# One image in the last group, value rows through HBM, constants ahead, experts' weights behind the last expansion: an image tower with attention and experts

## The chip, the cores and the metric

One core of one Trainium2 chip. The metric is device microseconds of one execution of the whole program. Three runs of the kernel before gave 909.96, 911.93 and 912.16 us; the median is 911.93.

## The reference

64 images of 3 x 96 x 96 are cut into 36 patches each (tokens), which makes 2304 rows of 256 channels. They pass an embedding, one attention layer (16 heads, a window), a layer norm, a second layer of causal attention with rotated queries and keys, and a layer of 8 experts of which each token takes the best two. A last layer norm ends it. All values are float32.

```python
h = patches @ W.T + b + pos                                  # 64 x 36 x 256
h = layernorm(h + attn0(h))                                  # scores within an image only
n = rmsnorm(h) ; q, k, v = n @ wq, n @ wk, n @ wv ; q, k = rope(q), rope(k)
x = h + softmax(causal(q k / 4)) v @ wo
n = rmsnorm(x) ; weights = top2(softmax(n @ router_w))
moe = sum_e weights[e] * (silu(n @ w_gate[e]) * (n @ w_up[e])) @ w_down[e]
out = layernorm(h + (x + moe))
```

## The kernel before

**Groups and steps.** Three images make a group of 108 rows, so there are 22 groups, and the last one holds a single image; its two other places are filled with copies of the first images and their results are not used. A group passes six stages, each in a step of its own, and in every step up to six groups are at work, each in another stage. The steps 0 to 5 are written out, 6 to 19 are a loop (`Fori`, two steps a turn), and 20 to 26 are written out again: there the last groups drain, with less and less work in a step. Every engine has its own list of instructions in `body(s, par, step)`, in an order written out by hand; `live(step, lag)` says whether a stage exists in a step. Waits are counters (`wait_ge`) on semaphores.

**One attention layer.** Layer 0 is `l == 0` in the code, the causal layer `l == 1`. TensorE makes the queries, keys and values (`project`, `project_v`). From step 3 on `project_v`, `project_out` and the embedding work on a high and a low part of both factors (`split_product`, L765 to L767, three products); ScalarE makes the high part, GpSimd the remainder (`low_x`, `low_o`, on L359 and L363, and `pat_low` on L412), and TensorE waits for the remainder. The weights are split in the same way once, in step 1: five by ScalarE on L562 and five remainders by GpSimd on L409. VectorE folds `ln1` into two weights in step 1 (L653, L654).

`scores` multiplies for each image of the group apart and adds up in PSUM (12 products, which the trace shows as 24 instructions, L813). For layer 1, VectorE adds the causal mask (L690) and takes the maximum (L695), GpSimd subtracts it (L378) and ScalarE takes the exponential (L473). `transpose_p` (L821) and `values` (L831) follow. For the values each group's rows are laid out anew: `spread_v` copies the value rows of each image three times, into 36 partitions each, nine DMAs from SBUF to SBUF on SyncE's queue (L300). GpSimd's `expand_v` (L352) then masks them by head. `values` so makes the results of every row with the keys of all three images; `first_image` on ScalarE (L484) and two instructions of VectorE (L637, `select`) pick the own image's, and `transpose_o` (L838) and `project_out` follow.

**Norm and routing.** VectorE adds the residual (`xr`), the pair norm is made by short VectorE instructions on two columns, of which `pair_m` (L628) is the last, and ScalarE makes `hb` from it (L511), which TensorE transposes (L779). Later stages make `h2` (L708), the router's logits, ranks and slots, and GpSimd scatters two copies of each row of `h2` to their expert's rows in HBM (L387, indirect DMAs). `h2` has two buffers; L708 waits for the scatter of the group two before it.

**Loading.** `attention_sp` issues the first patch tiles, the patch weights and half of the constants on SyncE's queue, the other half goes through ScalarE's. The first and the second expert's weights are brought in by GpSimd's queue in eight pieces of 672 KB, spread over steps 20 to 24, at the end of GpSimd's list of each step (L421), with a 129 KB store of zeros behind them (L426).

**Experts.** 43 tiles of 128 rows go through gate, up and down products (three products each, L1294 to L1296). GpSimd splits the next expert's weights (L1069, L1071) and loads them whole (2688 KB). ScalarE scales the result (`copy_y`, L1152) into `rr` or `hc`; SyncE stores it by tile (L1035). GpSimd fetches it back (`fetch`, L1099) and places its rows by token with an indirect DMA (`place`, L1112).

**The end.** GpSimd reads two results per token back in 9 batches (L1132), in a ring of five. TensorE adds them to the residual in PSUM by an identity (L1363); its first adds, of the residual, need no read rows. VectorE makes the statistics (L1258, L1261) and refines the inverse root (L1263 to L1276), ScalarE writes the rows (L1170) and SyncE stores them.

Of the kernel before, what the change touches and what calls it, by code (L numbers as in the profile page):

```python
# [24 lines left out]
IPG = 3  # L25
ROWS = IPG * SEQ
# [3 lines left out]
KT = DIM // 128  # L30
PT_TILES = PATCH_DIM // 128
# [26 lines left out]
PIECES = 4  # L58
PIECE = EXPERT_COLS // PIECES
WEIGHT_PIECES = {}  # L60
for i, at in enumerate((0, 1, 2, 2, 3, 3, 4, 4)):
    WEIGHT_PIECES.setdefault(LOOP_END + at, []).append((i // PIECES, i % PIECES))
assert PIECE * PIECES == EXPERT_COLS


def program(nc, patches, tok_w, tok_b, pos, a_wqk, a_wv, a_wo, b_wqk, b_wv, b_wo, ln1, ln2, router,
# [9 lines left out]
    yk = nc.dram_tensor("token_rows_out", [2 * TOKENS, DIM], f32, kind="Internal").ap()  # L76
    residual = nc.dram_tensor("residual", [GROUPS * ROWS, DIM], f32, kind="Internal").ap()

    ctx = ExitStack()
    with ctx:  # L80
# [30 lines left out]
        names = ("x_t", "xt", "qk", "v", "qm", "kx", "vs", "vrep", "vx", "s", "mx", "z", "e", "ri",  # L111
# [35 lines left out]
        y_in = [sem(f"y_in{i}") for i in range(3)]  # L147
# [72 lines left out]
        def early(*free):  # L220
            n = 1
            for f in free:
# [35 lines left out]
        late_consts = [(wo[0], a_wo), (win[0:ROWS], window), (wqk[1], b_wqk), (wv[1], b_wv), (ln1c[:], ln1),  # L258
                       (cosT, rope_cos), (sinT, rope_sin), (hm4b, headmask4b), (rotm, rotate), (wo[1], b_wo), (cau[0:ROWS], causal),
                       (ln2w[0:ROWS], ln2), (routw, router), (rb[:], region_base),  # L260
# [4 lines left out]
        def steps(eng, body):  # L265

            for s in range(PEEL):
                if s == 1:
                    eng.wait_ge(late_loaded, 16 * len(late_consts))
                body(s, s % 2, s)  # L270
# [9 lines left out]

        def live(step, lag):

            return step is None or lag <= step < GROUPS + lag
# [4 lines left out]
        def attention_sp(sp):  # L288
            sp.dma_start(pat[0], patches[:, 0:1].rearrange("p o (t r) -> p (o t) r", r=ROWS)).then_inc(pat_loaded[0], 16)
            sp.dma_start(tokw, tok_w).then_inc(tokw_loaded, 16)  # L290
            sp.dma_start(pat[1], patches[:, 1:2].rearrange("p o (t r) -> p (o t) r", r=ROWS)).then_inc(pat_loaded[1], 16)
            for dst, src in consts[0::2]:
                sp.dma_start(dst, src).then_inc(consts_loaded, 16)
            for dst, src in late_consts[0::2]:
                sp.dma_start(dst, src).then_inc(late_loaded, 16)

            def spread_v(l):
                for h in range(3):
                    for b in range(IPG):
                        sp.dma_start(vrep[l][SEQ * h:SEQ * (h + 1), b],  # L300
                                     vs[l][SEQ * b:SEQ * (b + 1)]).then_inc(AB[l]["vrep"], 16)

            def body(s, par, step):
# [8 lines left out]
                if live(step, 0):  # L312
# [3 lines left out]
                    spread_v(0)  # L316
                if live(step, 2):
# [4 lines left out]
                    spread_v(1)  # L322
# [8 lines left out]
        def attention_pool(pool):  # L331
# [14 lines left out]
            def expand_v(l, n):  # L346

                pool.wait_ge(AB[l]["vrep"], 144 * n)
# [1109 lines left out]
```

## Time and profile before

| | |
|---|---|
| median of three runs | 911.93 us |
| the profiled execution | 912.74 us |
| its span | 911.0 us |
| TensorE busy | 830.6 us, 91% |
| VectorE busy | 523.2 us, 57% |
| ScalarE busy | 349.9 us, 38% |
| GpSimd busy | 533.5 us, 59% |
| DMA | 88.23 MB, 97 GB/s over the span |
| chain that ended last | TensorE 79%, SyncE's queue 5%, DMA 4%, VectorE 3%, GpSimd 3% |

The span is what lies between the first and the last instruction of the profile; the execution's own time is 1.7 us longer. The chain that ended last is followed back from the last instruction, at each step to what released it. Busy shares are means over stages of different kinds: start (0 to some 70 us), loop (to some 400), drain of the last groups (to some 510), experts (to 876), and tail. A clock of 1.00 is TensorE's upper level, 2.4 GHz, and 0.50 the lower one, 1.2 GHz.

### The profile page before, as it was taken

To read this page: it belongs to the slowest core of one execution; us is meant where nothing else is said; L and a number is where in the kernel's file an instruction comes from. 1 tells how busy PE (TensorE), PEld (TensorE's weight loads), DVE (VectorE), ACT (ScalarE), POOL (GpSimd) and SP (SyncE) were. 2 spreads that over 40 slices of the span, in tenths; PEclk is the share of its full clock that TensorE was granted. 3 is DMA by queue.
4 is the path that set the end of the run, shared out by engine and by line. 5 is a ranking of instruction groups with operands and counts; after the bars stand their busy time and mean duration, and the time that the engine had idled before them with its cause. 6 is when DMAs were issued, how large, how long until landed. Compare 5 with 4: busy or idle time off the path is not lost.

```text
span 911.0 us, 20636 instructions
## 1 busy us (share of the span) xinstructions
PE 830.6 (91%) x6131; PEld 753.8 (83%) x6132; DVE 523.2 (57%) x1435; ACT 349.9 (38%) x942; POOL 533.5 (59%) x510
## 2 busy tenths in 40 slices
PE   5779999999999999999763599999999999999986
PEld 4668998999989999998653499999999999999952
DVE  1456667777677776775654554545545554545527
ACT  1434565656656566654444211111121111112115
POOL 2354565666665766655565698644647377784151
PEclk8889999999999999999895699999999999999998
DMA  6111222222222222212253634314140134443137
GB/s 206 44 46 52 57 76 66 67 66 78 66 72 65 67 78 61 76 51 84 71 175 103 200 145 156 145 39 150 35 153 26 35 126 156 138 152 93 58 92 248
DMA packets 61654, 88.23 MB, mean 97 GB/s; under 512 B 19477, under 2 KB 49482, under 8 KB 60852
## 3 DMA queue, kind: packets, MB, share of 16 engines
q1 hardware_dynamic: 47904, 41.26, 16.1%
q0 software_dynamic: 11216, 45.02, 14.6%
q10 hardware_dynamic: 2500, 1.52, 0.6%
q8 instruction: 17, 0.28, 0.1%
q14 instruction: 17, 0.14, 0.1%
HBM read 51.27 MB, written 22.80 MB: 81 GB/s over the span
## 4 chain that ended last, share of the span: by engine, by line
PE 79%; SPq 5%; issue 5%; DMA 4%; DVE 3%; POOL 3%; ACT 1%; ACTq 0%; POOLq 0%; DVEq 0%
PE L L788 7%; PE X L1294 5%; PE Y L813 4%; PE X L1295 4%; PE X L1296 4%; SPq L300 4%; PE L L1296 4%; PE L L1295 4%; PE L L1294 4%; PE X L813 4%; PE L L1318 4%; PE L L765 4%; PE Y L1295 3%; PE Y L1294 3%; PE Y L1296 3%
## 5 line engine op out<-in xcount | busy, mean ns | idle before, releaser
L1224 DVE CAST act_high<-L 128x512 fp32r<-128x512 f32 x86 | 53.7, 624 | 167.0 <-PE L L1318 167.0
L1069 POOL TENSOR_TENSOR w_high<-raw,nil 128x5376 fp32r<-128x5376 f32 x7 | 64.0, 9148 | 76.3 <-PE L L1296 76.3
L363 POOL TENSOR_TENSOR ot_low<-work,ot_high 128x216 fp32r<-128x216 f32 x44 | 24.9, 566 | 126.5 <-ACT ot_high L493 126.5
L1294 PE MATMUL L<-w_high,act_high 128*128 x301 | 92.0, 306 | 0.0
L352 POOL TENSOR_TENSOR work<-work 108x768 f32<-108x768 f32 x44 | 69.2, 1574 | 37.5 <-DMA work<-work 36.3
L1296 PE MATMUL L<-w_high,act_low 128*128 x301 | 85.4, 284 | 0.0
L788 PE MATMUL L<-work 128*128 128x108 f32 x616 | 81.1, 285 | 4.4 <-ACT xt_high L463 3.0
L1295 PE MATMUL L<-w_low,act_high 128*128 x301 | 85.0, 283 | 0.0
L1071 POOL TENSOR_TENSOR w_low<-raw,w_high 128x5376 fp32r<-128x5376 f32 x7 | 82.8, 11824 | 0.5
L788 PEld LDWEIGHTS L<-work 128*128 128x128 f32 x616 | 75.5, 199 | 8.6 <-ACT xt_high L463 6.2
L1145 ACT ACTIVATE sg<-Y 128x384 f32<-128x384 f32 x43 | 21.1, 491 | 148.4 <-PE Y L1296 148.4
L1294 PE MATMUL X<-w_high,xhigh 128*128 x172 | 68.8, 400 | 1.3 <-DVE xlow L1226 1.2
L1295 PE MATMUL X<-w_low,xhigh 128*128 x172 | 68.3, 397 | 0.0
L1296 PE MATMUL X<-w_high,xlow 128*128 x172 | 67.9, 395 | 0.0
L1145 ACT ACTIVATE sg<-X 128x512 f32<-128x512 f32 x43 | 25.8, 599 | 96.6 <-PE X L1296 96.6
L1294 PE MATMUL Y<-w_high,xhigh 128*128 x172 | 61.5, 358 | 0.0
L1295 PE MATMUL Y<-w_low,xhigh 128*128 x172 | 58.2, 338 | 0.0
L1296 PE MATMUL Y<-w_high,xlow 128*128 x172 | 58.0, 337 | 0.0
L1294 PEld LDWEIGHTS L<-w_high,act_high 128*128 128x128 f32 x301 | 57.6, 191 | 0.1
L1295 PEld LDWEIGHTS L<-w_low,act_high 128*128 128x128 f32 x301 | 57.6, 191 | 0.0
L1296 PEld LDWEIGHTS L<-w_high,act_low 128*128 128x128 f32 x301 | 57.3, 190 | 0.0
L1112 POOL DMA_INDIRECT token_rows_out<-yt,cidx x42 | 43.1, 1026 | 22.2 <-issue 10.9
(229 smaller groups left out, 2396.4 us busy)
## 6 DMA issues: line engine op xcount, KB each, us to landing
raw<-in_expert_w POOLq DMA_DIRECT2D x6, 2688.0 KB, 9.1
work<-work SPq DMA_DIRECT2D x396, 36.0 KB
work<-in_patches SPq DMA_DIRECT2D x22, 324.0 KB, 3.1
xa<-expert_rows_in SPq DMA_DIRECT2D x43, 128.0 KB, 2.1
raw<-in_expert_w POOLq DMA_DIRECT2D x8, 672.0 KB, 5.9
yt<-expert_rows_out POOLq DMA_DIRECT2D x42, 128.0 KB, 2.4
raw<-token_rows_out POOLq DMA_DIRECT2D x18, 256.0 KB, 4.6
expert_rows_out<-rr SPq DMA_DIRECT2D x22, 128.0 KB, 1.7
```

The lines of the kernel that those rows point to most:

```text
L300: sp.dma_start(vrep[l][SEQ * h:SEQ * (h + 1), b], vs[l][SEQ * b:SEQ * (b + 1)]).then_inc(AB[l]["vrep"], 16)
L352: P.tensor_tensor(vx[l][0:ROWS].rearrange("p b (h d) -> p b h d", d=VW)[:, :, :, 0:HD], vrep[l][0:ROWS].rearrange("p b (h d) -> p b h d", ...
L788: last = T.matmul(qk_bank[:, j * ROWS:(j + 1) * ROWS], wqk[l][:, t, j * 128:(j + 1) * 128], xt[l][:, t, 0:ROWS], start=t == 0, stop=t == K ...
L813: last = T.matmul(ps[0:ROWS, r, t * 144:(t + 1) * 144], qm[l][64 * r:64 * r + 64, t, b], keys[64 * r:64 * r + 64, :, SEQ * b:SEQ * (b + 1) ...
L1069: P.tensor_tensor(h, raw[e % RAW][:], nil[:].to_broadcast([128, EXPERT_COLS]), ALU.add).then_inc(high_part, 1)
L1071: P.tensor_tensor(l, raw[e % RAW][:], h, ALU.subtract).then_inc(experts_ready, 1)
L1112: P.indirect_dma_start(yk, bass.IndirectOffsetOnAxis(cidx[i][:, 0:1], 0), src, None, bounds_check=2 * TOKENS - 1, oob_is_err=False)\
L1145: A.activation(sgb[h][:], S[h][:, 0, 0:HALF[h]], ACT.Silu).then_inc(sg[h], 1)
L1224: V.tensor_copy(high, src).then_inc(high_done, 1)
L1294: T.matmul(ps, x[0], w_high, start=start, stop=False)
L1295: T.matmul(ps, x[0], w_low, start=False, stop=False)
L1296: return T.matmul(ps, x[1], w_high, start=False, stop=stop)
```

## The change

Eight parts:

- `images(step, lag)` is 1 for the last group and 3 otherwise. `scores`, `values`, `select` and `transpose_o` take it: for the last group there is one score product instead of three, values of one image, and no selection.
- `spread_v` stores the group's value rows to HBM with one DMA, waits until they have landed, and reads them back with three DMAs, one for each third of the partitions. ScalarE's value buffer is free when the store has landed.
- The patch weights go first on ScalarE's queue. SyncE issues its half of the constants, waits for all constants, and issues the second patch tile and eight late weights only then. All other late constants go through ScalarE's queue.
- The first two weights (patches, layer 0's values) are split in step 0, the other three in step 1.
- VectorE folds `ln1` behind the sum of the embedding and the positions in step 1.
- The first two experts are loaded with one DMA each, both in step 24, on GpSimd's queue right behind the last `expand_v(1)`.
- The last two expert tiles are placed straight from `rr` and `hc` instead of the last one alone.
- `refine` has five instructions per batch; the sum of variance and epsilon is merged into the first of them.

```diff
+        late_weights = [(wo[0], a_wo), (wqk[1], b_wqk), (wv[1], b_wv), (cosT, rope_cos), (sinT, rope_sin), (rotm, rotate),
+                        (wo[1], b_wo), (ln2w[0:ROWS], ln2)]
...
+        def images(step, lag):
+            return LAST_ROWS // SEQ if step == GROUPS - 1 + lag else IPG
...
             sp.dma_start(pat[0], patches[:, 0:1].rearrange("p o (t r) -> p (o t) r", r=ROWS)).then_inc(pat_loaded[0], 16)
-            sp.dma_start(tokw, tok_w).then_inc(tokw_loaded, 16)
-            sp.dma_start(pat[1], patches[:, 1:2].rearrange("p o (t r) -> p (o t) r", r=ROWS)).then_inc(pat_loaded[1], 16)
             for dst, src in consts[0::2]:
                 sp.dma_start(dst, src).then_inc(consts_loaded, 16)
-            for dst, src in late_consts[0::2]:
+            sp.wait_ge(consts_loaded, 16 * len(consts))
+            sp.dma_start(pat[1], patches[:, 1:2].rearrange("p o (t r) -> p (o t) r", r=ROWS)).then_inc(pat_loaded[1], 16)
+            for dst, src in late_weights:
                 sp.dma_start(dst, src).then_inc(late_loaded, 16)
...
-            def spread_v(l):
+            def spread_v(l, n, images):
+                sp.dma_start(value_rows[l][0:images * SEQ], vs[l][0:images * SEQ]).then_inc(AB[l]["v_out"], 16)
+                sp.wait_ge(AB[l]["v_out"], 16 * n)
                 for h in range(3):
-                    for b in range(IPG):
-                        sp.dma_start(vrep[l][SEQ * h:SEQ * (h + 1), b],
-                                     vs[l][SEQ * b:SEQ * (b + 1)]).then_inc(AB[l]["vrep"], 16)
+                    sp.dma_start(vrep[l][SEQ * h:SEQ * (h + 1), 0:images],
+                                 value_rows[l][0:images * SEQ].rearrange("(b k) d -> k b d", k=SEQ)).then_inc(AB[l]["vrep"], 16)
...
+            def low_weights(first, end):
+                for i in range(first, end):
+                    w, w_parts = to_split[i]
+                    pool.wait_ge(pat_high, i + 1)
+                    P.tensor_tensor(w_parts[1][:], w, w_parts[0][:], ALU.subtract).then_inc(pat_low, 1)
...
                 if live(step, 3):
                     expand_v(1, s - 2)
+                if step == GROUPS + 2:
+                    pool.wait_ge(AB[0]["v"], 3)
+                    pool.wait_ge(AB[1]["v"], 1)
+                    pool.wait_ge(AB[0]["y"], 2)
+                    pool.wait_ge(pat_low, len(to_split))
+                    for e in range(RAW):
+                        pool.dma_start(raw[e][:], expert_w[:, e]).then_inc(expert_loaded[e], 16)
                 if live(step, 0):
                     low_x(0, s + 1)
+                if step == 0:
+                    pool.wait_ge(tokw_loaded, 16)
+                    low_weights(0, 2)
...
                 if step == 1:
-                    pool.wait_ge(tokw_loaded, 16)
-                    for i, (w, w_parts) in enumerate(to_split):
-                        pool.wait_ge(pat_high, i + 1)
-                        P.tensor_tensor(w_parts[1][:], w, w_parts[0][:], ALU.subtract).then_inc(pat_low, 1)
+                    low_weights(2, len(to_split))
...
         def attention_act(act):
+            act.dma_start(tokw, tok_w).then_inc(tokw_loaded, 16)
             for dst, src in consts[1::2]:
                 act.dma_start(dst, src).then_inc(consts_loaded, 16)
-            for dst, src in late_consts[1::2]:
+            for dst, src in late_consts:
...
-                    for w, w_parts in to_split:
-                        A.activation(w_parts[0][:], w, ACT.Copy).then_inc(pat_high, 1)
+                for w, w_parts in {0: to_split[:2], 1: to_split[2:]}.get(step, ()):
+                    A.activation(w_parts[0][:], w, ACT.Copy).then_inc(pat_high, 1)
...
-                        for b in range(IPG):
+                        for b in range(images):
                             last = T.matmul(ps[0:ROWS, r, t * 144:(t + 1) * 144], qm[l][64 * r:64 * r + 64, t, b],
...
-                    if at == TILES - 1:
-                        pool.wait_ge(y_copied, TILES)
+                    if at is not None and at >= TILES - 2:
+                        pool.wait_ge(y_copied, at + 1)
                         src = yb[at % 2][:]
...
-                    V.tensor_scalar(ve[:, b], mvs[:, b, :, 1:2], LN_EPS, None, ALU.add).then_inc(refined, 1)
...
-                    V.tensor_tensor(t, y, y, ALU.mult).then_inc(refined, 1)
+                    V.scalar_tensor_tensor(u, mvs[:, b, :, 1:2], LN_EPS, y, ALU.add, ALU.mult).then_inc(refined, 1)
```

## Rows read from the trace of the kernel before

**Rows 1.** Stages: us, engines' busy time (instructions), clock, DMA share, GB/s.

```profile
200.00:400.00 200.00, 196.00 (x1798) 184.18 (x1797) 142.82 (x463) 120.67 (x362) 132.31 (x148) 1.00 0.25 68
```

**Rows 2.** Chain of waits, 0 to 70: start us, us, what.

```profile
5.02 7.88 DMA base_row<-in_base_rows
...
13.80 0.43 DVE xa L669
...
46.31 4.54 DVE pair_m L628
```

**Rows 3.** Waits of PE, 400 to 500: us, times, longest.

```profile
PE L L765 <- POOL xt_low L359: 5.4, 3, 3.2
```

**Rows 4.** Chain of waits, 860 to 911.

```profile
879.08 2.12 DMA token_rows_out<-rr,cidx
...
885.58 5.32 PE X L1363 x8
...
904.71 0.67 DVE stats L1258 x2
```

**Rows 5.** Timeline, 0 to 60: start, us, what, [idle before <- releaser].

```profile
6.92 5.14 PE L773 MATMUL L<-raw,work 128*108 128x256 f32 x12 [6.92 <-DMA raw<-in_tok_w]
...
24.93 0.41 DVE L653 TENSOR_SCALAR work<-work,ln1c 128x384 f32<-128x384 f32 x1
...
30.66 0.72 PE L821 MATMUL X<-ident,work 108*108 108x108 f32 x6
...
40.97 3.44 POOL L409 TENSOR_TENSOR tokw_low<-raw,tokw_high 128x1536 fp32r<-128x1536 f32 x1
```

**Rows 6.** Timeline, 451 to 472.

```profile
450.99 6.81 SPq L300 DMA_DIRECT2D work<-work  x9
...
461.37 1.49 POOL L352 TENSOR_TENSOR work<-work 108x768 f32<-108x768 f32 x1 [0.80 <-DMA work<-work]
```

**Rows 7.** Waits of PE, 20 to 100.

```profile
PE L L779 <- ACT hb L511: 2.6, 1, 2.6
```

**Rows 8.** Stretches of PE: us, busy (instructions), clock, DMA share, GB/s.

```profile
51.50:56.30 4.80, 4.77 (x25) 0.64 0.06 17
445.60:450.50 4.90, 4.81 (x22) 0.50 0.16 46
```

**Rows 9.** DMA issues, whole run: count, KB each, us to landing.

```profile
raw<-in_expert_w POOLq DMA_DIRECT2D x6, 2688.0 KB, 9.1
...
work<-in_patches SPq DMA_DIRECT2D x22, 324.0 KB, 3.1
...
expert_rows_out<-rr SPq DMA_DIRECT2D x22, 128.0 KB, 1.7
...
expert_rows_in<-zero POOLq DMA_DIRECT2D x7, 129.0 KB, 5.8
```

**Rows 10.** DMA issues, 100 to 200.

```profile
work<-work SPq DMA_DIRECT2D x96, 36.0 KB
```

**Rows 11.** Timeline, 470 to 525.

```profile
472.25 3.69 PE L813 MATMUL X<-work 64*108 64x144 f32 x24
...
473.56 0.19 POOL L371 TENSOR_TENSOR totb<-totb,cntb 108x8 bf16<-108x8 bf16 x1
...
478.95 1.15 POOL L378 TENSOR_TENSOR work<-work,mx 108x576 f32<-108x576 f32 x1
...
483.58 3.08 PE L831 MATMUL X<-work 108*108 108x153 f32 x12 [0.25 <-ACT work L478]
...
487.23 1.04 DVE L637 SCALAR_TENSOR_TENSOR work<-X,work 108x272 f32<-108x272 f32 x2 [2.78 <-ACT work L484]
...
495.07 0.47 DVE L708 SCALAR_TENSOR_TENSOR h<-rr,nrm,work 36x256 f32<-36x256 f32 x1
```

**Rows 12.** Timeline, 868 to 911.

```profile
875.51 0.47 ACT L1152 ACTIVATE rr<-L,dw 128x256 f32<-128x256 f32 x1 [3.63 <-PE L L1296]
...
879.63 3.60 PE L1363 MATMUL L<-raw,ident 128*128 128x512 f32 x8
```

More of the change, by code:

```diff
@@ L146, in program @@
         dw_loaded = [sem(f"dw_loaded{i}") for i in range(2)]
-        y_in = [sem(f"y_in{i}") for i in range(3)]
+        y_in = [sem("y_in")]
         spare_zeroed, base_loaded, rows_ready = (sem(n) for n in ("spare_zeroed", "base_loaded", "rows_ready"))
@@ L321, in body @@
                         sp.wait_ge(AB[1]["vx"], before_it)
-                    spread_v(1)
+                    spread_v(1, now, images(step, 2))
                 if live(step, 4):
@@ L628, in newton_pair, with select @@
                 V.tensor_scalar(pm[0:ROWS], r, mv[0:ROWS, 0:1], -1.0, ALU.mult, ALU.mult).then_inc(p_dve, 1)
-            def select(l, ps, n):
-                for b in (1, 2):
+            def select(l, ps, n, images):
+                for b in range(1, images):
                     if b == 1:
@@ L650, in body @@
                 nR = s - 3
-                if step == 1:
-                    for t in range(KT):
-                        V.tensor_scalar(wqk[1][:, t], wqk[1][:, t], ln1c[:, t:t + 1], None, ALU.mult).then_inc(ln_folded, 1)
-                        V.tensor_scalar(wv[1][:, t], wv[1][:, t], ln1c[:, t:t + 1], None, ALU.mult).then_inc(ln_folded, 1)
                 if live(step, 2):
@@ L669, in body @@
                     V.tensor_tensor(xa[par][0:ROWS], Lb[3][0:ROWS, 0:DIM], posb[0:ROWS], ALU.add).then_inc(x_ready, 1)
+                if step == 1:
+                    for t in range(KT):
+                        V.tensor_scalar(wqk[1][:, t], wqk[1][:, t], ln1c[:, t:t + 1], None, ALU.mult).then_inc(ln_folded, 1)
+                        V.tensor_scalar(wv[1][:, t], wv[1][:, t], ln1c[:, t:t + 1], None, ALU.mult).then_inc(ln_folded, 1)
                 if live(step, 2):
@@ L717, in body @@
                 if live(step, 1):
-                    select(0, Y, s)
+                    select(0, Y, s, images(step, 1))
                 if live(step, 2):
@@ L876, in body @@
                 if live(step, 3):
-                    scores(1, X, s - 2)
+                    scores(1, X, s - 2, images(step, 3))
                 if live(step, 0):
@@ L908, in body @@
                         pe.wait_ge(AB[0]["z"], s)
-                    values(0, Y, s)
+                    values(0, Y, s, images(step, 1))
                 if live(step, 4):
@@ L933, in body @@
                 if live(step, 3):
-                    values(1, X, s - 2)
+                    values(1, X, s - 2, images(step, 3))
                 if live(step, 1):
@@ L941, in body @@
                         pe.wait_ge(AB[0]["on"], s)
-                    scores(0, Y, s + 1)
+                    scores(0, Y, s + 1, images(step, 0))
                 if live(step, 4) and not draining(step):
```

94 lines of the change are left out of this document (44 added, 50 removed).

## Prediction

> **What bounds the kernel now.** Three views were read in this order. The stage table comes first: in the loop TensorE is busy 196.0 of 200 us at full clock [rows 1], so whatever leaves the other engines there is worth nothing, and the change has to earn its time in the start, the drain of the last groups, and the tail. The chain of waits of the start [rows 2] is to be read for its long pieces: a constant that lands at 12.90, although its DMA was issued at 5.02, and a VectorE instruction on two columns, `pair_m`, that takes 4.54 us. TensorE's waits in the drain come next: three stops, 5.4 us, for `xt_low` of GpSimd [rows 3]. The chain of the tail [rows 4] shows the last indirect store at 879.08, the first sums until 890.90, and then VectorE from batch to batch.
>
> The sums are made against the profiled execution, 912.74 us (span 911.0 and 1.7 around it); it is 0.8 above the median of the runs, 911.93.
>
> **Start.** The first embedding runs 6.92 to 12.06 [rows 5], yet its sum with the positions waits until 13.80 [rows 2], because VectorE first does four setup instructions on constants that land at 12.90. Ahead of them in the queues stood the second patch tile and late constants; these now come behind. I take the constants as landed by 11, the sum then follows the embedding at 12.1: -1.7. The patch weights move to ScalarE's queue, where they share the DMA engines with the other queue's weights; half a microsecond either way, and with it -0.9 to -2.3. ScalarE issues five DMAs more ahead of its first copy, which has to wait for TensorE anyway; uncovered they would be 5 x 0.75 at most. The late weights are issued only when SyncE has seen the constants; they are wanted from step 1, some 10 us later, and cost nothing unless they take that long.
>
> The folding of `ln1` moves behind that sum in step 1, and GpSimd's first two weight remainders move into step 0. The remainder of the patch weights takes 3.44 [rows 5]; the next has a third of the columns, some 1.2. `pair_m` shows what this does: it has VectorE operands in SBUF alone and stood still while GpSimd worked [rows 2]. GpSimd would now be busy from about 21.2 for 3.44 + 1.2, then the expansion of 1.5 [rows 6] and a remainder of 0.6, to 27.9. Four folds of 0.41 or less [rows 5] then end at 29.2; mask and exponential, about 1.1, let the transposes of P begin at 30.3. They began at 30.66 [rows 5], which would be 29.0. So +1.4, with 0 as the other end if the fold gets in between.
>
> That wait outlasted GpSimd's longest instruction there: 4.54 is over 3.44, and the 3.44 one had ended at 44.4, before 46.31. The Trainium skill (SBUF — State Buffer, section "SBUF: two separate sides") says that the shared port is held for one whole instruction. By that rule the fold would go in at about 25.9 and the +1.4 would go; this case's row is longer than one instruction, so the sum goes by the row.
>
> In step 1, three remainders are left for GpSimd instead of five: with 3.44 and 1.2 gone from the list it is free near 45.1, before `pair_m` asks at 46.31. The normalised rows then come as TensorE ends the projection, and its stop of 2.6 us for `hb` goes [rows 7]. What followed that stop ran at a granted clock of 0.64, 4.77 us of work [rows 8]; without the stop it is 4.77 x 0.64 = 3.1, -1.6 more. I take -4.2; the ends are -2.6 (no clock) and -4.3. Start in all: -1.7 + 1.4 - 4.2 = -4.5.
>
> **Value rows.** Nine issues on SyncE's queue take 6.81 us and the rows are used 10.4 us after the first issue (450.99 to 461.37, [rows 6]). Now: one store, then three reads. A store of 128 KB lands in 1.7, a read of 324 KB, which is what the three move together, in 3.1 [rows 9]; with two more issues of at most 0.75 it is 1.7 + 0.1 + 1.5 + 3.1 = 6.4, and 5 if issues cost half. So the rows come 4 us earlier. In the loop this hides behind TensorE. The queue is held 4 us by each instead of 6.8: 96 copies in 100 us [rows 10], 18 a step, make 18.75 us a step, so nothing is queued there longer than now.
>
> **Drain.** All three `xt_low` stops came of GpSimd standing at an expansion whose rows had not landed, with the remainder behind it: -5.4. After the longest, TensorE worked 4.81 us at clock 0.50, the lower level [rows 8]: at the upper one half of it, -2.4. (The other stops' clock, about 1 us, I leave out.) Ends: 0 and -9.
>
> In step 24 the scores of the last group take 3.69 for 24 instructions [rows 11]; one image leaves 8, 2.46 less; the maximum that the subtraction needs, some 1.5 behind the scores, then comes at 475.0 and is in time. GpSimd's subtraction began at 478.95, right behind the expansion of 1.5, which so stood until 477.45. With rows in time the expansion follows the group count (473.56 to 473.75, [rows 11]) and ends at 475.25. But then the two loads of experts' weights stand in front of the subtraction: two issues of 0.6, 1.2 in all, which before came behind it. It starts at 476.45: -2.5, where it could have been -3.7. The values, 3.08 for 12 instructions of 153 columns [rows 11], have 51; weight loads then set their pace, I take 0.175 each: -1.0 (0 to -2). Two selections, 1.04, go [rows 11].
>
> Against this stands a wait that is moved: the scatter of group 20 is issued behind the weights on the same GpSimd queue, and `h2` of the last group (495.07, [rows 11]) waits for that scatter, since it reuses its buffer. A 129 KB store behind a weight piece on that queue lands in 5.8, one of 128 KB on another in 1.7 [rows 9]: the queue keeps its order. A whole expert lands in 9.1 [rows 9], two of them in about 9.1 + 7.1 if the second only adds its moving; from 475.25 that is 491.5, the scatter 0.6 later, 492.1. `h2` would be ready at 495.07 - 2.5 - 1.0 - 1.0 = 490.6: +1.5. Ends: 0, and +5.5 if it is 18.2 and then a scatter of 2.7. ScalarE and GpSimd themselves need the two experts later than that. Drain: -5.4 - 2.4 - 2.5 - 1.0 - 1.0 + 1.5 = -10.8.
>
> **Tail.** The last two tiles are placed from where ScalarE leaves them. The last of these is ready at 875.98 [rows 12], its store was issued at 879.08 [rows 4]: -3.0 for the rows read back, which landed at 885.5. TensorE's own first eight adds end at 883.23 [rows 12], so that now both come together; it no longer stands before the next eight, which took 5.32 [rows 4] at half clock in part, against 3.60 for eight at full clock [rows 12]. The second batch is summed at 886.8 instead of 890.9: -4.1. From there VectorE took 13.8 us for seven batches (890.90 to 904.71, [rows 4]), 1.97 each; the merged refinement saves an independent instruction, 0.1 each. I count nothing for it, since each batch needs 512 KB from HBM there and writes 256 KB, and with the rest four microseconds shorter the reads may set the pace. Ends: -3.0 (all paced by DMA) and -5.0.
>
> **Sum.** -4.5 - 10.8 - 4.1 = -19.4, so 893.3 against 912.74, and 892.5 against the median.
>
> **The rivals.**
> 1. *The fold slips in.* If VectorE gets the port at the end of GpSimd's running instruction, the 1.4 go: 891.1. For it: other small VectorE instructions were not held up. Against: the 4.54. This is what the port rule of the Trainium skill named above would give. 0.14.
> 2. *The weights cost more.* Scatter at 18.2 + 2.7 behind the first issue, +4 on the forecast: 896.5. For it: the 9.1 is a landing from issue, and stores of other queues share the engines. 0.12.
> 3. *The read-back is no earlier.* If store and reads together take the 10.4 of today, the stops remain: drain -1 - 1 of the smaller products, +1.2 of the weights' issues and +1.5: nothing; 912.74 - 4.5 - 4.1, or 903.3 against the median. For it: no row shows rows read back right behind their store. Against: 1.7 and 3.1. 0.11.
> 4. *SyncE's queue becomes the bound: slower.* The queue now stands still until the store has landed. Two spreads and about 1.1 us of other issues have 18.75 us in a step; above 8.8 us each the loop stretches. At 9.8 (three issues of 0.75 and a store of 7.5) each of 14 loop steps grows by 2.0: 920 even with start and tail gained. It speaks for it that every step passes here, against it that a store has 1.7. 0.06.
> 5. *It does nothing:* the gains lie beside another chain, 912. Against it, the stops are TensorE's own. 0.03.
>
> **How the numbers follow.** Forecast 892.5 with 0.54, its own range 888 to 897. Within about 0.3% (2.7 us) a run of this kernel can't be told from no change. Cases 1 to 3 are faster too: 0.91 faster, 0.03 the same, 0.06 slower. The range goes from 886 (both clock terms, the selections and the refinement in full) to 901, which leaves out most of case 3 and case 4.
>
> **What would show it.** The sum with the positions near 12.1; `pair_m` below 0.5; no stop for `hb` or `xt_low`; expansions that don't wait for a DMA; a VectorE fold of over 1 us in step 1 (or not: rival 1); `h2` of the last group waiting for a scatter; no stop of TensorE before the first sums of rows. Wrong would be an expansion that still waits, or a loop step above 18.75.

## The result, and the profile after

The changed kernel took 889.26 us, the median of four runs (888.16 to 890.09), beside 912.04 for the kernel before: ratio 0.975, 95% interval 0.9727 to 0.9774. The profiled execution took 890.09 us with a span of 887.9, against 912.74 and 911.0. Between the two profiled executions 22.65 us went, where the sum of the forecast had 19.4.

The traces are compared by marks, places in the order of the work that both have. Each mark's shift against the kernel before is read off the start of the same instruction; what a stretch gave is the difference of two shifts. A transpose of normalised values is named by the step in which its values were made, and by the layer.

| mark | before | after | shift |
|---|---|---|---|
| first sum with the positions (`xa`) | 13.80 | 11.76 | -2.0 |
| `xa` of step 1 | 26.23 | 22.11 | -4.1 |
| P transposed, step 1 | 30.66 | 26.68 | -4.0 |
| normalised values transposed, first layer, step 2 | 61.12 | 51.54 | -9.6 |
| the same, first layer, steps 7 and 20 (the loop) | 159.15, 408.53 | 148.53, 397.93 | -10.6 |
| the same, first layer, step 21 | 431.39 | 417.16 | -14.2 |
| the same, second layer, step 23 | 471.85 | 451.85 | -20.0 |
| the same, second layer, step 24 (last group) | 489.07 | 464.66 | -24.4 |
| `h2` of the last group | 495.07 | 474.97 | -20.1 |
| last tile scaled by ScalarE | 875.51 | 855.48 | -20.0 |
| end of the span | 911.0 | 887.9 | -23.1 |

The loop is unchanged: from the first to the last of its marks the shift stays at -10.6, and a step takes 19.18 us in both kernels (159.15 to 408.53 in 13 steps, 148.53 to 397.93). The gain was made at both ends, and 4.3 us of it were given back between the last group's values and its `h2`.

The start, in the timeline of the changed kernel (start us, us, engine, line, what, and in brackets idle time and releaser). It answers to [rows 2] and [rows 5]:

```profile
11.76 0.42 DVE L678 TENSOR_TENSOR xa<-L,work 108x256 f32<-108x256 f32 x1
...
16.82 0.32 SPq L298 DMA_DIRECT2D value_rows<-work  x1
...
20.13 1.17 SPq L301 DMA_DIRECT2D work<-value_rows  x3
...
22.45 0.75 DVE L681 TENSOR_SCALAR work<-work,ln1c 128x384 f32<-128x384 f32 x1
...
23.63 1.51 POOL L353 TENSOR_TENSOR work<-work 108x768 f32<-108x768 f32 x1 [0.66 <-DMA work<-value_rows]
23.71 1.58 DVE L682 TENSOR_SCALAR raw<-raw,ln1c 128x256 f32<-128x256 f32 x1
...
41.18 0.23 DVE L637 TENSOR_SCALAR pair_m<-pair_s,mv 108x2 f32<-108x2 f32 x1
```

The sum comes at 11.76, `pair_m` takes 0.23 instead of 4.54, and the first group's rows are used 6.8 us after the store was issued (16.82 to 23.63).

TensorE's waits in the drain, 390 to 480 (us, times, longest), answer to [rows 3]. Below them VectorE's wait for a transfer, 440 to 480, and then the chain of waits there:

```profile
PE L L792 <- DVE h L721: 10.4, 2, 7.2
PE L L778 <- POOL ot_low L370: 4.7, 4, 2.0
PE L L851 <- DVE work L658: 3.7, 2, 2.4
```

```profile
DVE h L721 <- DMA expert_rows_in<-h,slot: 4.5, 1, 4.5
```

```profile
455.15 1.05 POOL raw L387 x2
456.32 1.17 POOL work L395
457.69 1.04 POOL expert_rows_in L404
...
459.04 15.84 DMA expert_rows_in<-h,slot
474.97 0.49 DVE h L721
```

No stop for `xt_low` is left. What is late instead is the scatter of group 20 (groups counted from 1, the last is 22): issued at 459.04 behind the two loads of weights (455.15), it lands 15.84 us later, and `h2` stood 4.5 us for it.

The chain of the tail, which answers to [rows 4] and [rows 12]:

```profile
855.48 0.48 ACT rr L1165
...
856.81 2.07 DMA token_rows_out<-rr,cidx
...
861.17 4.89 DMA raw<-token_rows_out
...
866.10 1.98 PE X L1376 x4
...
872.36 7.28 DMA raw<-token_rows_out
...
879.69 2.00 PE X L1376 x4
```

From ScalarE's last scaling to the second batch summed it is 855.48 to 868.08, 12.6 us, where it was 15.4 (875.51 to 890.90). Then the reads set the pace: the last one lands 7.28 us after its issue.

### The profile page after: what moved, and what is told of

The parts are those of the page before. It is cut to its first block, busy times and chain, and to the rows that moved or that the text cites. A ratio compares the mean times of both kernels' runs of the same rounds, so it can differ in the third digit from the quotient of the medians.

```text
span 887.9 us, 20369 instructions
## 1 busy us (share of the span) xinstructions
PE 817.1 (92%) x6099; PEld 741.9 (84%) x6100; DVE 514.5 (58%) x1422; ACT 349.3 (39%) x942; POOL 529.3 (60%) x503
## 3 DMA queue, kind: packets, MB, share of 16 engines
q0 software_dynamic: 10304, 44.89, 14.2%
## 4 chain that ended last, share of the span: by engine, by line
PE 50%; issue 21%; POOL 20%; DMA 5%; DVE 2%; ACT 1%; SPq 1%; POOLq 0%; ACTq 0%; DVEq 0%
PE X L1307 5%; PE X L1308 5%; PE X L1309 4%; PE L L1309 4%; PE L L1307 4%; PE L L1308 4%; POOL expert_rows_in L404 4%; PE L L1331 4%; POOL work L353 4%; PE Y L1308 3%; PE Y L1307 3%; PE Y L1309 3%; POOL pat_low L426 3%; POOL work L395 2%; POOL work L420 2%
## 5 line engine op out<-in xcount | busy, mean ns | idle before, releaser
L801 PE MATMUL L<-work 128*128 128x108 f32 x616 | 78.0, 278 | 4.3 <-ACT xt_high L470 3.8
L801 PEld LDWEIGHTS L<-work 128*128 128x128 f32 x616 | 72.1, 192 | 9.1 <-ACT xt_high L470 7.6
L1239 DVE TENSOR_TENSOR act_low<-L,act_high 128x512 fp32r<-128x512 f32 x86 | 53.7, 624 | 3.0
```

The costliest lines, as they stand in the source:

```text
L801: last = T.matmul(qk_bank[:, j * ROWS:(j + 1) * ROWS], wqk[l][:, t, j * 128:(j + 1) * 128], xt[l][:, t, 0:ROWS], start=t == 0, stop=t == K ...
L1239: V.tensor_tensor(low, src, high, ALU.subtract).then_inc(low_done, 1)
```

## The experiments

All kernels but the last were timed in three rounds beside the kernel before. Their intervals are about half a per cent to either side, 4 to 5 us, so the verdicts rest on the traces, and on times where several agree. Even the traces differ between executions of the same instructions, at the start and in steps 21 to 23, as two sections below show.

| kernel | median us | ratio to before, interval |
|---|---|---|
| changed | 889.3 | 0.975, 0.9727 to 0.9774 |
| w_step20 | 887.1 | 0.974, 0.9695 to 0.9784 |
| w_behind_scatter | 887.4 | 0.9745, 0.9697 to 0.9794 |
| pieces_back | 884.2 | 0.9717, 0.9667 to 0.9768 |
| w_early | 884.5 | 0.9716, 0.9672 to 0.976 |
| w_early_three | 888.8 | 0.9763, 0.9715 to 0.981 |
| spread_old | 892.8 | 0.9807, 0.9762 to 0.9853 |
| old_pieces | 897.1 | 0.9848, 0.979 to 0.9906 |
| consts_old | 893.2 | 0.9796, 0.9751 to 0.9841 |
| split_step1 | 893.4 | 0.9814, 0.9759 to 0.9869 |
| tail_fetch | 893.1 | 0.9803, 0.9753 to 0.9852 |
| refine_old | 890.8 | 0.9772, 0.9711 to 0.9834 |
| fold_busy | 894.4 (one run) | none |

### The weights and the scatter

The theory: the scatter is late because of the order on GpSimd's queue, and `h2` waits for nothing else. First the two loads were moved to the ends of steps 20 and 21.

```diff
-                if step == GROUPS + 2:
-                    for e in range(RAW):
-                        pool.dma_start(raw[e][:], expert_w[:, e])
+                if step in (LOOP_END, LOOP_END + 1):
+                    e = step - LOOP_END
+                    pool.dma_start(raw[e][:], expert_w[:, e])
```

> The changed kernel with one edit: the two loads of experts' weights are issued whole at the end of steps 20 and 21 instead of behind the expansion of step 24. Theory (the scatter of group 20 lands late because it stands behind the two loads on GpSimd's queue, and h2 of the last group waits for it): h2, which came at 474.97, is no longer held; by the 24.4 us that its predecessors were ahead of the kernel before it would come at 495.07 - 24.4 = 470.7, and the time falls by 4.3 to about 885; another 1 us if the two issues ahead of the subtraction (1.05 us) also counted. Rival A (h2 waits for something else than the order on the queue, as traffic of the last steps): 889, no change. Rival B (the loads disturb the value rows of steps 20 and 21 instead): the stops for xt_low come back, 889 to 892.

Measured: 887.1 us. `h2` came at 472.62, and the chain no longer passes through the scatter. That is half of the 4.3. The other half is not `h2`'s: the normalised values of step 23 were already 2.6 us later than in the changed kernel (454.41 instead of 451.85).

Then the loads stayed in step 24 but went behind the scatter.

```diff
                     for k in range(2):
                         P.indirect_dma_start(xs, ...)
+                if step == GROUPS + 2:
+                    for e in range(RAW):
+                        pool.dma_start(raw[e][:], expert_w[:, e])
```

> The changed kernel with one edit: in step 24 the two loads are issued behind the two scatter instructions of group 20 instead of ahead of the remainder, the subtraction and the scatter. Theory (order on the queue): the scatter lands some 2 to 5 us after its issue, h2 is free at about 470, the time falls by 4.3 to 5.3, to 884 to 885; ScalarE's first copy of weights would then be the next to be late, by less than 1 us. Rival A (the traffic of the loads holds up the scatter wherever it stands in the order): h2 still at 473 to 475, 888 to 890.

Measured: 887.4 us. `h2` came at 471.68, so the scatter was indeed held by what stood ahead of it on its queue. But the wait moved: in the chain a store of the residual on SyncE's queue, 108 KB, takes 8.26 us beside the loads, and SyncE's work for the expert phase begins behind it.

```profile
471.28 8.26 DMA residual<-res
479.61 0.54 SPq L1005
```

Rival A was half right: not the scatter, but another transfer was held up by the traffic. The Trainium skill (DMA: Bandwidth & Descriptors, section "Queues, rings and completion order") says that each DMA engine takes turns between the queues that have work, a packet at a time, and drains each ring in order. What is measured here agrees with both halves: the scatter that stood behind the loads on one queue (15.84 us to landing), and the slowed store on another (8.26 us). In this kernel the values of step 23 were late as well, by 1.35 us (453.20), although its instructions are those of the changed kernel up to there. So the late step 23 of the run before need not come from the loads.

To have neither order nor traffic in the drain, the loads went to the ends of steps 4 and 5.

```diff
-                if step in (LOOP_END, LOOP_END + 1):
+                if step in (4, 5):
```

> The changed kernel with one edit: the two loads of experts' weights are issued whole at the ends of steps 4 and 5, long before the drain. With the loads in steps 20 and 21, h2 came at 472.6 instead of the 470.7 that the order on the queue alone would give, and TensorE's clock was at 0.78 in 420 to 440 where it was 0.89. Theory D (what was left then is the traffic of the loads beside the drain): h2 at 470.7 or before, 884 to 885.5, and nothing lost in steps 4 to 6, where TensorE is the bound. Rival E (the rest is the lower clock that follows from other waits of the drain, whatever the loads do): 886.5 to 888. Rival F (the loads hold up the start of the loop): over 889.

Measured: 884.5 us. `h2` came at 469.94, 5.0 before the changed kernel, and the loop shows no loss. The row (timeline of VectorE):

```profile
469.94 0.47 DVE L722 SCALAR_TENSOR_TENSOR h<-rr,nrm,work 36x256 f32<-36x256 f32 x1
```

Time and `h2` are those of theory D, but its reason, the traffic of the loads beside the drain, is not shown. From the mark of step 21 to that of step 23 this kernel took 33.92 us at a granted clock of 0.95, the one with the loads in steps 20 and 21 took 37.14 at 0.82, and the changed kernel 34.69 at 0.90. Two kernels further below, which leave the loads in step 24 and differ from the changed kernel only in step 0 (GpSimd kept busy) or only in the tail (old fetch), have nearly the same two ends (us, busy and instructions by engine, clock, DMA share, GB/s):

```profile
423.42:457.21 33.79, 24.77 (x204) 21.96 (x203) 23.25 (x84) 19.35 (x62) 22.17 (x27) 0.95 0.20 64
```

```profile
419.04:456.20 37.16, 28.57 (x204) 25.91 (x202) 23.34 (x84) 19.22 (x62) 21.95 (x27) 0.82 0.19 58
```

So the 2.6 us by which step 23 was late with the loads in steps 20 and 21 go with the clock of the execution, as rival E has it, and not with the place of the loads; the 886.5 to 888 of rival E did not come, in an execution that had the higher clock, 0.95. What the place of the loads does show in every trace is the wait for the scatter: from the last group's transpose to its `h2` it is 9.1 to 10.3 us in the seven kernels that issue the loads ahead of the scatter in step 24, and 5.8 to 6.0 in the seven others, the kernel before among them.

### Value rows and pieces: four kernels

What took the stops away? The forecast put all of it on the value rows. So the old spread was put into the changed kernel.

```diff
-                sp.dma_start(value_rows[l][...], vs[l][...])
-                sp.wait_ge(AB[l]["v_out"], 16 * n)
                 for h in range(3):
-                    sp.dma_start(vrep[l][...], value_rows[l][...])
+                    for b in range(IPG):
+                        sp.dma_start(vrep[l][SEQ * h:SEQ * (h + 1), b], vs[l][SEQ * b:SEQ * (b + 1)])
```

> The changed kernel with the value rows spread as before: nine copies from SBUF to SBUF, no rows in HBM. Theory (the rows' time decides the drain): the three stops for xt_low return (from step 21 to step 23 the changed kernel gained 9.4 us on the one before, from -10.6 to -20.0), the expansion of step 24 is late again (2.5 to 3.7), and 1 us in steps 3 to 5: 899 to 903. Rival (the rows come hardly earlier through HBM, and the gain is from the other edits): 889 to 892.

Measured: 892.8 us, 6 below the lower end of the theory, which so failed. TensorE lost 1.0 us once for `xt_low`, and step 21 gained 3.6 us (from -9.4 to -13.0) with the nine copies as it had with the rows in HBM. From step 21 on to step 23 it gained 5.2 more, so 8.9 in all; the kernels with the rows in HBM and the loads in step 24 gained 6.9 to 10.3 there, so no loss by the copies can be seen. What was kept from the theory: the 1.0 us between steps 2 and 7 did go (the shift stays at -9.6 to -9.4), and the last group's step gained 3.0 instead of 4.4.

The kernel before had had something else in those steps: pieces of the experts' weights, which now were gone. Two more kernels complete the square of spread and weights.

```diff
+                for e, piece in WEIGHT_PIECES.get(step, ()):
+                    col = slice(piece * PIECE, (piece + 1) * PIECE)
+                    pool.dma_start(raw[e][:, col], expert_w[:, e, col]).then_inc(expert_loaded[e], 16)
```

> The changed kernel with the experts' weights loaded again in eight pieces over steps 20 to 24, as in the kernel before; the value rows still go through HBM. The kernel with the nine copies inside SBUF and the weights behind the expansion of step 24 had lost only 3.5 us, and its expansions of steps 21 and 22 waited 1.2 and 1.6 us where those of the kernel before waited 3.4 and 3.6. Theory A (the stops for xt_low need both, the copies and the pieces beside them; either edit alone takes them away): no stop for xt_low here, h2 not held by its scatter, 886 to 888. Theory B (the pieces alone made the stops): expansions that wait for their rows and stops of 3 to 5 us, 892 to 896.

> The changed kernel with both put back: nine copies inside SBUF, and the weights in eight pieces over steps 20 to 24; start, one image and tail stay changed. Theory A (copies and pieces together make the stops): the drain of steps 21 to 23 as in the kernel before; against that kernel there remain the start (9.6), the smaller last group (2 to 4.4) and the tail (3.1): 894 to 897, with expansions that wait 3 us and more in steps 21 and 22. Theory C (the pieces do nothing, and what the copies cost is the 3.5 us already seen): 890 to 892.

| | weights behind the expansion of step 24 | weights in pieces, steps 20 to 24 |
|---|---|---|
| rows through HBM | 889.3 | 884.2 |
| nine copies in SBUF | 892.8 | 897.1 |

Theory A holds in its direction in both. With the rows in HBM the pieces disturb nothing: no stop for `xt_low`, `h2` at 469.94 again. With the copies, the pieces cost 4 us, and TensorE stops for `xt_low` again, 400 to 480 (us, times, longest):

```profile
PE L L783 <- POOL xt_low L370: 2.8, 2, 2.1
```

That is half of the 5.4 of the kernel before [rows 3], and steps 21 to 23 still gained 3.7 us on it (from -7.7 to -11.3), where theory A had them as before. Against the 6.9 to 10.3 that these steps gained with the rows in HBM, copies and pieces together are worth some 3 to 7 us there (an estimate from these shifts); what made the rest of the gain isn't shown. GpSimd's waits for rows, 400 to 470, of the kernel with copies and late weights, and of the one with copies and pieces (us, times, longest):

```profile
POOL work L352 <- DMA work<-work: 3.9, 3, 1.6
```

```profile
POOL work L357 <- DMA work<-work: 11.7, 4, 4.1
```

Nine copies that end up to 1.6 us too late alone end up to 4.1 us too late beside pieces of weights. So the rows through HBM are worth 3.5 us by the medians with the loads where the change put them, and 12.9 where they had been (5.2 and 11.9 by the ratios, since the kernel before had 912.0 us beside the changed kernel, 911.2 and 910.4 in these two sessions); and the move of the weights, taken by itself, cost 5.1 us (3.0 by the ratios) once the rows went through HBM. The kernel with pieces and the one with loads in steps 4 and 5 both beat the changed kernel and the one before by their medians. Their intervals overlap with that of the changed kernel, and what shows the gain apart from that is `h2`, 5.0 us earlier in both.

### One image in the last group

With the scatter out of the way, three images were put back.

```diff
         def images(step, lag):
-            return LAST_ROWS // SEQ if step == GROUPS - 1 + lag else IPG
+            return IPG
```

> The kernel with the loads in steps 4 and 5, and beside it the last group's scores, values and selection for three images again. Theory (with the scatter out of the way the cut to one image counts in full): 4.4 us slower than that kernel, the sum of the 2.5, 1.0 and 1.0 of the forecast, and what the last step gained in the changed kernel (from -20.0 to -24.4). Rival (scores and values of the last group lie beside another wait): within 1 us of it.

Measured: 888.8 us, 4.3 more than with one image. Between steps 23 and 24 the gain on the kernel before is 0.4 us instead of 4.9, and `h2` comes at 474.51 instead of 469.94. The theory holds. 474.51 is also where the scatter of the changed kernel let `h2` go (474.97), so nearly all that the smaller group had won was waited away there.

### The start

> The changed kernel with the loads of the start in their old order and on their old queues (second patch tile and token weights ahead of the constants on SyncE's queue, late constants shared by both queues). Theory 1 (the earlier constants give the 2.0 us of the sum with the positions and, since TensorE then works on at full clock, another 2.0 in step 0): the sum at 13.8 again, a stretch of about 12 us at a clock near 0.7 behind it, 893.3. Theory 2 (as the forecast: only the sum, 1.7): 891. Rival (the full clock in step 0 has another cause, as the remainders that moved): the clock stays 1.0 and the time is 891.3.

```diff
-            act.dma_start(tokw, tok_w)
+            sp.dma_start(tokw, tok_w)
+            sp.dma_start(pat[1], ...)
             for dst, src in consts[0::2]:
...
-            sp.wait_ge(consts_loaded, 16 * len(consts))
-            sp.dma_start(pat[1], ...)
```

Measured: 893.2 us, and the sum with the positions at 13.67; in the eleven experiments with constants in front it was at 11.76 to 12.07. So 1.6 to 1.9 us belong to the order of the loads. The other 2 us are not shown. From the first `xa` to that of step 1, which runs the same TensorE instructions everywhere, the changed kernel took 10.35 us at a granted clock of 1.00, this one 11.97 at 0.86, and of the kernels that share the changed kernel's start some had 1.00, some 0.85 or 0.86, and two 0.72 or 0.73 and 12.3 to 12.6 us. Stretch 12 to 24 of the changed kernel, and of the one with the old fetch of the tail (us, busy and instructions by engine, clock, DMA share, GB/s):

```profile
12.00:24.00 12.00, 8.65 (x62) 6.82 (x62) 4.65 (x9) 4.67 (x10) 5.59 (x4) 1.00 0.75 249
```

```profile
12.00:24.00 12.00, 10.91 (x58) 9.03 (x58) 2.76 (x4) 3.99 (x8) 3.69 (x2) 0.72 0.71 230
```

The same code, after the same embedding, ran a part of this stretch at 1.2 GHz in one execution and all of it at 2.4 in the other. The kernel before had 0.72. Up to 2 us of the 22.65 are therefore this, and theory 1 named the time for a reason that the rows don't bear out.

Next, the splits of the patch weights and the first value weights went back to step 1.

```diff
-                if step == 0:
-                    low_weights(0, 2)
                 if step == 1:
-                    low_weights(2, len(to_split))
+                    low_weights(0, len(to_split))
```

> The changed kernel with the splits of the patch weights and of the first value weights back in step 1 (ScalarE's copies and GpSimd's remainders), the fold left where it is. Theory (they stood in front of pair_m): pair_m of step 1 takes 4 to 4.5 us again, TensorE stops 2 us and more for hb, and works on at a lower clock; of the 5.6 us that the changed kernel gained between the transposes of P of step 1 and the normalised values of step 2, 4 to 5.6 come back: 893 to 895. Rival (constants and fold gave that gain): pair_m below 0.5 and 889 to 890.

Measured: 893.4 us. `pair_m` stood 4.18 us, TensorE stopped 2.3 for `hb`, and from P in step 1 to the normalised values of step 2 only 1.5 us were gained on the kernel before (from -2.8 to -4.3) instead of 5.6. The theory holds. In its timeline `pair_m` ends with the last of GpSimd's subtractions for weights and patches, having stood over three places where one of them ended and the next began:

```profile
41.31 1.27 POOL L362 TENSOR_TENSOR wo_low<-raw,wo_high 128x512 fp32r<-128x512 f32 x1
42.38 4.18 DVE L633 TENSOR_SCALAR pair_m<-pair_s,mv 108x2 f32<-108x2 f32 x1
42.53 1.27 POOL L362 TENSOR_TENSOR wv_low<-raw,wv_high 128x512 fp32r<-128x512 f32 x1
43.76 1.27 POOL L362 TENSOR_TENSOR wo_low<-raw,wo_high 128x512 fp32r<-128x512 f32 x1
44.98 1.56 POOL L424 TENSOR_TENSOR pat_low<-work,pat_high 128x648 fp32r<-128x648 f32 x1
46.48 0.58 POOL L366 TENSOR_TENSOR xt_low<-work,xt_high 128x216 fp32r<-128x216 f32 x1
```

Does the fold stand still in the same way? GpSimd was kept busy while VectorE folds.

```diff
                     pool.wait_ge(pat_high, i + 1)
+                    if i == 1:
+                        for spare in (sgb[0], acb[0], sgb[1], acb[1]):
+                            n = spare.shape[1]
+                            P.tensor_tensor(spare[:], raw[0][:, 0:n], raw[0][:, 512:512 + n], ALU.subtract)
```

> The changed kernel with four more GpSimd subtractions (512, 512, 384 and 384 columns, into buffers not yet in use) between the remainder of the patch weights and that of the first value weights in step 0, so that GpSimd works without a pause while VectorE folds ln1. Read from the trace: the four fold instructions, and not the time. Theory 1 (VectorE stands still until GpSimd has no next instruction ready, as pair_m did for 4.5 us over four instructions): the first fold takes 4 us and more. Theory 2 (VectorE gets in at the end of each GpSimd instruction): the first fold takes under 1.7 us, each of the others up to 1.7, and they end about where GpSimd's chain does.

The timeline of VectorE and GpSimd:

```profile
23.45 1.26 POOL L365 TENSOR_TENSOR sg<-raw 128x512 f32<-128x512 f32 x1
...
23.85 1.08 DVE L685 TENSOR_SCALAR work<-work,ln1c 128x384 f32<-128x384 f32 x1
...
24.68 1.38 POOL L365 TENSOR_TENSOR ac<-raw 128x512 f32<-128x512 f32 x1
24.85 1.35 DVE L686 TENSOR_SCALAR raw<-raw,ln1c 128x256 f32<-128x256 f32 x1
26.02 1.04 POOL L365 TENSOR_TENSOR sg<-raw 128x384 f32<-128x384 f32 x1
26.13 1.15 DVE L685 TENSOR_SCALAR work<-work,ln1c 128x384 f32<-128x384 f32 x1
27.03 1.11 POOL L365 TENSOR_TENSOR ac<-raw 128x384 f32<-128x384 f32 x1
27.20 1.08 DVE L686 TENSOR_SCALAR raw<-raw,ln1c 128x256 f32<-128x256 f32 x1
```

Theory 2 holds: each fold ends 0.1 to 0.2 us after a GpSimd instruction has (24.93 after 24.71, 26.20 after 26.06), one fold to each, and takes 1.1 to 1.35 us instead of 0.41 or less. The Trainium skill (SBUF — State Buffer, section "SBUF: two separate sides") says that VectorE and GpSimd share a port that one of them holds for a whole instruction while the other is blocked. The folds agree with it, as each got in behind one instruction. The 4.18 and 4.54 of `pair_m`, over several instructions, don't. Why an instruction on two columns stands longer than one on 384 isn't settled by these runs.

### The tail

```diff
-                    if at is not None and at >= TILES - 2:
+                    if at is not None and at >= TILES - 1:
```

> The changed kernel with the last tile but one stored and read back before it is placed, as before; only the last tile is placed from where ScalarE leaves it. Theory (the read-back stood in front of the sums): from ScalarE's last scaling to the second batch summed it took 15.4 us before and 12.6 in the changed kernel; 2.2 to 2.8 come back, 891.5 to 892. Rival (the reads pace the tail whatever its start): within 1 us of the changed kernel.

Measured: 893.1 us. The last indirect store was issued at 862.73, 3.57 us after ScalarE's last scaling (859.16), the figure of the kernel before to the hundredth, instead of 1.33. The second batch was summed 15.6 us after that scaling instead of 12.6, so the theory holds, with 3.0 us. Its end came 34.9 us after the scaling (span 894.1), against 32.4 in the changed kernel: 2.5 us.

```diff
-                    V.scalar_tensor_tensor(u, mvs[:, b, :, 1:2], LN_EPS, y, ALU.add, ALU.mult)
+                    V.tensor_scalar(ve[:, b], mvs[:, b, :, 1:2], LN_EPS, None, ALU.add)
+                    V.tensor_tensor(t, y, y, ALU.mult)
+                    V.tensor_tensor(t, t, v, ALU.mult)
...
-                    V.tensor_tensor(t, u, y, ALU.mult)
```

> The changed kernel with the refinement of before, six VectorE instructions a batch instead of five. Theory (the saved instruction is covered: in the changed kernel VectorE goes from batch to batch in 1.74 us instead of 1.95, but then the ninth batch waits 1.3 us for its rows): VectorE's pitch is 1.95 again and its wait for the ninth batch goes; the end moves by 0.1 to 0.5 us. Rival (the pitch counts in full): 7 x 0.2 = 1.4 us slower, 890.7.

Measured: 890.8 us, the number of the rival; but the trace has it otherwise. From the last scaling to the end it is 32.3 us (859.06 to 891.4), in the changed kernel 32.4. VectorE's pitch is 1.95 again, and its wait for the ninth batch is gone: its waits for sums, of this kernel and of the changed one, are

```profile
DVE stats L1271 <- PE X L1376: 12.6, 2, 11.3
```

```profile
DVE stats L1271 <- PE X L1376: 14.5, 3, 11.3
```

The theory holds for this execution: the saved instruction is waited away at the last reads. The 1.5 us of the median aren't found in this execution's tail; ahead of it, step 0 ran at a clock of 0.72 and steps 21 to 23 at 0.82. Its four runs lie between 886.85 and 894.25, to both sides of the changed kernel.

## Why the prediction was right, and where it was not

The time and the direction were right, and the changed kernel lies within the range. The sum was 3 us short. That it came so near is in part luck: the terms that gave more than forecast make 7.7 us, 2.1 of them the clock of step 0, and those that gave less 4.5.

| term | forecast | measured in the profiled runs |
|---|---|---|
| sum with the positions | -1.7 | -2.0 |
| clock in step 0 | none | -2.1 |
| fold behind the sum | +1.4 | +0.1 |
| `pair_m`, `hb`, clock, to step 2 | -4.2 | -5.6 |
| steps 3 to 7 | none | -1.0 |
| stops of `xt_low` and clock, steps 21 to 23 | -7.8 | -9.4 |
| subtraction, values, selections of the last group | -4.5 | -4.4 |
| `h2` behind the scatter | +1.5 | +4.3 |
| expert phase | 0 | +0.1 |
| tail | -4.1 | -3.1 |
| around the span | 0 | +0.5 |
| sum | -19.4 | -22.6 |

- **Start.** The order of the loads gave what was said. The fold was the step that failed: rival 1 described it. Its mechanism is shown with GpSimd kept busy; here the folds also met 0.66 us in which GpSimd waited for rows. That `pair_m` would find GpSimd free came true, but the 45.1 for it does not follow from the rows: three remainders of 1.23 from 40.97 and the patch tile's of 1.55 make 46.2, hardly ahead of the 46.31. (In the changed kernel GpSimd was done at 40.79, and `pair_m` came at 41.18.) It gave 5.6, over the upper end of 4.3: from P in step 1 to the values of step 2, TensorE's idle time fell by 2.6, as forecast, and its busy time for the same 122 instructions by 3.0 (21.26 to 18.25, at a clock of 0.93 instead of 0.83), where the sum had 1.6. In the other kernels with these instructions this stretch gave 4.4 to 5.6. The clock of step 0 was left out, and no term should have been made of it, as it differs between executions of one code.
- **Value rows.** At the start they were used 6.8 us after the first issue, near the 6.4 of the sum. The 1.0 us of steps 3 to 7 was overlooked: [rows 1] begins at 200, and the first steps behind the start were taken to be like it. All eleven kernels with the rows in HBM gained 1.0 or 2.7 us there, the two with the copies nothing.
- **Drain.** The stops went, and their size was near, but that is partly the execution: the 9.4 of steps 21 to 23 were 6.9 to 10.3 in other executions of the same instructions. The reason given, that the expansion's rows had not landed, is what the rows of before show, but why they had not landed was missed: the copies beside pieces of weights, as far as the four kernels above show it. The forecast took the 10.4 us of [rows 6] as the price of the copies, and the queue of GpSimd as a matter of 1.2 us of issues. The last group's three terms came out at 4.4 and were shown apart at 4.3.
- **Scatter.** Rival 2's mechanism, inside a forecast that had it at +1.5: the scatter landed 19.7 us after the first load's issue (455.15 to 474.88). The sum had taken 16.8, the rival 20.9. So of the step "two experts in 9.1 + 7.1 and the scatter 0.6 behind" the size failed, not the order: the two loads landed 9.1 and 18.6 us after their issues, the second so 10.1 us behind the first and not 7.1, and the scatter 0.5 behind it. In the other six kernels with the loads ahead of the scatter the wait cost 3.1 to 3.8 us, where it is 4.3 here. `h2` itself was ready 15.3 us after that issue, where the sum had 15.35 (475.25 to 490.6).
- **Tail.** The end "all paced by DMA", 3.0, is what came. "No stop of TensorE before the first sums" was wrong: it waited 0.9 us for the second batch. To count nothing for the refinement was right in the two executions that were compared.
- **Rivals 3 to 5.** The read-back was earlier, a step of the loop did not grow, and the gain was not beside another chain. The 18.75 us for a loop step, worked out from a count of copies in 100 us, was misread: it is 19.18 in both kernels, so "a step above 18.75" could not have told that the forecast was wrong.

## What to carry to other kernels

A wait for a transfer has two sides, the transfer and what runs beside it: take away either and look which one is enough, before the gain is put down to one of them. A bulk load goes where nothing that is queued behind it, or shares the DMA engines with it, is awaited soon; here that was in steps 4 and 5, or in pieces. And an edit whose gain ends at another wait (the smaller last group, the shorter refinement) shows its worth only when that wait is removed first.

## What the runs showed of the hardware

- TensorE's granted clock differed between executions of the same instructions: 1.00, 0.86 or 0.72 over 12 to 24 us, worth up to 2.3 us, and 0.82 to 0.95 in steps 21 to 23, worth up to 3.4 us (33.79 against 37.16). Two single profiles can't be compared there.
- The same value rows, laid out in two ways, were slowed very differently by a load: beside pieces of 672 KB the reader of nine copies inside SBUF waited up to 4.1 us instead of 1.6, and after a store and three reads through HBM beside the same pieces it did not wait.
- On SyncE's queue a read of value rows from HBM takes 0.4 us to issue (1.17 for three), a copy inside SBUF 0.76 [rows 6].
- A VectorE instruction on SBUF operands waited for GpSimd's running instruction and then got in (the folds, 1.08 to 1.35 us instead of 0.41 or less), but one on two columns stood 4.2 to 4.5 us over several of them.
